# A two-layer MetaFormer block on one core: chains of VectorE in turns, schedules in portions, the k maximum in two parts, beta behind the Gram product, a fourth class

**Profile.** One profiled execution on the slowest core, in us unless ns is written; L12 is line 12 of the kernel. 1 busy time (PEld: TensorE's weight loads), 2 busy tenths in 40 slices (PEclk: granted clock), 3 DMA queues, 4 the chain that ended last, 5 costly groups with the idle time before them and its releaser, 6 DMA issues.

```text
span 504.2 us, 11542 instructions
## 1 busy us (share of the span) xinstructions
PE 410.9 (81%) x3104; PEld 380.2 (75%) x3104; DVE 294.6 (58%) x1073; ACT 229.9 (46%) x501; POOL 307.3 (61%) x358
## 2 busy tenths in 40 slices
PE   5988687168999999999667577735989999999990
PEld 2676376167999999999537467734879999999990
DVE  5965976977433333338898468897753333333652
ACT  2864656164455455454344412204635554554540
POOL 6321476777777777764462004777777777777550
PEclk9999989669999999999969678666999999999996
DMA  7910011323233233373094000132423323446525
GB/s 236 339 38 0 2 43 50 95 69 88 74 103 92 80 97 107 107 239 124 33 307 110 1 1 26 48 92 59 107 70 99 96 80 86 110 105 221 195 79 177
DMA packets 40939, 51.47 MB, mean 102 GB/s; under 512 B 7888, under 2 KB 28752, under 8 KB 40752
## 3 DMA queue, kind: packets, MB, share of 16 engines
q1 hardware_dynamic: 32240, 32.90, 23.5%
q0 software_dynamic: 8640, 17.84, 10.4%
HBM read 28.79 MB, written 21.92 MB: 101 GB/s over the span
## 4 chain that ended last, share of the span: by engine, by line
PE 54%; DVE 35%; issue 5%; DMA 2%; DVEq 1%; ACT 1%; POOL 0%; SPq 0%; POOLq 0%
PE psum L976 23%; PE psum L990 22%; DVE stats L1106 5%; PE psum L963 3%; DVE xn L1141 2%; DVE x_sb L1211 2%; DVEq L1419 1%; PE psum L916 1%; DVE w_tile L1422 1%; DVE ln_t L1097 1%; DVE ln_t L1098 1%; DVE rstd L1099 1%; DMA qkv<-result 1%; DVE qkv L1398 1%; DVE x_sb L1401 1%
## 5 line engine op out<-in xcount | busy, mean ns | idle before, releaser
L605 POOL DMA_INDIRECT result<-qkv x142 | 139.5, 982 | 59.8 <-ACT qkv L751 32.2
L976 PE MATMUL psum<-xg_t,w_tile 128*128 128x128 f32 x1136 | 155.2, 281 | 19.8 <-DVE xg_t L1421 18.4
L594 POOL DMA_INDIRECT slot_x<-xn,slot x128 | 127.0, 993 | 67.7 <-issue 33.4
L976 PEld LDWEIGHTS psum<-xg_t,w_tile 128*128 128x128 f32 x1136 | 141.4, 196 | 24.0 <-DVE xg_t L1421 22.5
L990 PE MATMUL psum<-w_sb,h_t 128*128 x1136 | 152.5, 278 | 0.2
L990 PEld LDWEIGHTS psum<-w_sb,h_t 128*128 128x128 f32 x1136 | 139.2, 193 | 1.4 <-issue 0.6
L745 ACT ACTIVATE h_t<-psum 128x512 f32<-128x512 f32 x142 | 84.8, 597 | 98.7 <-PE psum L976 96.1
L1421 DVE COPY xg_t<-psum 128x128 f32<-128x128 f32 x142 | 41.3, 291 | 148.5 <-PE psum L963 131.2
L751 ACT ACTIVATE qkv<-psum,qkv 128x128 f32<-128x128 f32 x142 | 52.3, 368 | 46.2 <-PE psum L990 45.3
L1422 DVE COPY w_tile<-w_sb 128x512 f32 x142 | 62.8, 442 | 0.4 <-issue 0.4
L656 ACT ACTIVATE xn<-x_sb,shift,rstd 128x128 f32<-128x128 f32 x72 | 29.7, 482 | 35.3 <-DVE shift L1129 35.3
(11 more groups left out here) (224 smaller groups left out, 459.8 us busy)
## 6 DMA issues: line engine op xcount, KB each, us to landing
qkv<-slot_x SPq DMA_DIRECT2D x142, 65.0 KB, 1.9
qkv<-result SPq DMA_DIRECT2D x16, 512.0 KB, 5.1
w_sb<-in_L_ffn_W SPq DMA_DIRECT2D x2, 2048.0 KB, 11.2
result<-qkv POOLq DMA_INDIRECT x142, 2.4
slot_x<-xn,slot POOLq DMA_INDIRECT x128, 2.4
out<-x_sb SPq DMA_DIRECT2D x8, 256.0 KB
slot_x<-empty SPq DMA_DIRECT2D x16, 65.0 KB, 2.1
x_sb<-in_x SPq DMA_DIRECT2D x1, 1024.0 KB, 8.0
```

Of the source, the lines that this page charges most:

```text
L594: nc.gpsimd.indirect_dma_start(slot_x[l], bass.IndirectOffsetOnAxis(ap=slot[:, k, t:t + 1], axis=0), xn[:, t, :], None).then_inc(dispatche ...
L605: nc.gpsimd.indirect_dma_start(result[l], bass.IndirectOffsetOnAxis(ap=xg.bitcast(I32)[:, n % RING, AIM:AIM + 1], axis=0), y[:, n % RING, ...
L976: last = nc.tensor.matmul(bank[2 + o][:, t * P:(t + 1) * P], w1_tile[:, o, t * P:(t + 1) * P], xg_t[:, o, :], start=True, stop=True)
```

**Old kernel.**

| | before |
|---|---|
| median of 3 runs | 506.4 us (506.39 to 507.83) |
| profiled execution, own time | 505.92 us |
| its span in the trace | 504.2 us |
| mean granted clock of TensorE | 0.906 |
| busy TensorE, VectorE, ScalarE, GpSimd | 410.9, 294.6, 229.9, 307.3 us |
| instructions of VectorE | 1073 |
| chain that ended last | TensorE 54%, VectorE 35%, issue 5% |

**Task.**

```python
x = x + conv(ln_c(x), w_qkv, w_out, b_out)   # linear attention: k's softmax over 256 pixels of an image, 8 heads
t = tokens(x)                                # 4096 tokens of 128 channels
t = t + moe(ln_t(t), Wr, W1, W2)             # 8 experts, top 2, gelu, gates from a softmax of all logits
x = image(t)
x = x + whiten(ln_c(x), gamma, beta)         # below
t = tokens(x)
t = t + moe(ln_t(t), Wg, W1, W2)             # 8 experts, top 2, silu, gates from a softmax of the two logits

def whiten(f, gamma, beta):                  # 4 groups of 32 channels
    f = f - mean(f)
    cov = (1 - EPS) * f @ f.T / (N - 1) + EPS * eye
    sig, P = cov / trace(cov), eye
    for _ in range(3):
        P = (3 * P - P @ P @ P @ sig) / 2
    return (P / sqrt(trace(cov))) @ f * gamma + beta
```

**Change tried.** Generators take the place of straight sequences on VectorE: `link` issues an instruction, yields, and waits for it only when it is resumed, and `together` resumes several chains in turn. Expert choice and scale, slots and gates, and scale and centring run together. The reciprocal square root has 8 links in place of 11, and in whitening it stands between the iterations. The maximum of k is taken in two parts for group 1 as it was for group 0. Level 0 is scheduled after the attention of group 1 (layer 0) or beside the second route (layer 1); the other levels are scheduled in the slot loop, five steps after each slot from the third on, and the last route's slots and gates follow slot 1. The last level has four classes, and the results of seven blocks are loaded ahead of the last give-back. ScalarE normalises blocks 0 to 3 before whitening, the provisional centre comes from block 0 alone, results are combined one step a slot from slot 58, and beta is added once the Gram product is done.

```diff
...
 
-LEVELS = 4
-LEVEL_TILES = TILES // LEVELS
-LEVEL_BLOCKS = LEVEL_TILES // BLK
+LEVEL_TILES = ((8, 8, 8, 8), (8, 8, 8, 8))
+CLASS_ENDS = (((8,), (16,), (16, 24), (16, 24, 28, 32)), ((8,), (16,), (16, 24), (16, 24, 28, 32)))
...
+RESULTS = tuple((((0, 4), LEVEL_STARTS[l][-1] + E), ((4, 6), TOPK * 24 + E - 1), ((6, 7), TOPK * 28 + E - 1))
+                for l in range(LAYERS))
...
-COMBINE = ((0, 4), (4, 6), (6, 8))
-CENTRE_BLOCKS = 3
-COMBINE_AT = 63
-LATE_NORM_AT = 5
+CENTRE_BLOCKS = 1
+COMBINE_AT = (58, 58)
+STEPS_PER_SLOT = 5
+EARLY_STORES = 4
+LATE_NORM_AT = 2
 WARM_BEFORE_SLOTS = (0, 12)
-GIVE_BACK_AMONG = ((12, 13, 14, 15), tuple(range(16)))
+GIVE_BACK_AMONG = (((), (), (12, 13, 14, 15), tuple(range(16))), ((), (), (12, 13, 14, 15), tuple(range(16))))
...
-         ("whiten",): [Norm(0, 6, dve=2, act=2), Norm(6, 8, dve=2, act=2)],
+         ("whiten",): [Norm(0, 4, act=BLK), Norm(4, 8, dve=2, act=2)],
...
-                    for blocks, last in ((range(*COMBINE[0]), FIRST_DONE), (range(*COMBINE[1]), SECOND_DONE)):
-                        if s == min(last + RING, SLOTS - 1):
-                            wait_returned(sp, l, last - 1)
-                            load_results(l, blocks)
+                    for blocks, done in RESULTS[l]:
+                        if s == done + RING:
+                            wait_returned(sp, l, done - 1)
+                            load_results(l, range(*blocks))
                     load_slot(l, s)
+                for blocks, done in RESULTS[l]:
+                    if done + RING >= SLOTS:
+                        wait_returned(sp, l, done - 1)
+                        load_results(l, range(*blocks))
...
-                    for b in range(*COMBINE[0]):
+                    for b in range(EARLY_STORES):
                         store_out(b)
                 wait_returned(sp, l, SLOTS - 1)
-                load_results(l, range(*COMBINE[2]))
+                load_results(l, range(BLOCKS - 1, BLOCKS))
...
                     pool.wait_ge(affine_loaded, 48)
+                    pool.wait_ge(gram_done, 1)
                     for b in range(BLOCKS):
                         wait_normed(pool, ("whiten",), b)
                         add_bias(b, beta_sb)
...
-            def rsqrt(y, v, v_half, bits, t):
-
-
-                then(nc.vector.tensor_scalar(bits, v.bitcast(I32), 1, None, ALU.logical_shift_right))
-                then(nc.vector.tensor_scalar(y.bitcast(I32), bits, -1.0, RSQRT_GUESS, ALU.mult, ALU.add))
-                for n in range(3):
-                    then(nc.vector.tensor_tensor(t, y, y, ALU.mult))
-                    then(nc.vector.tensor_tensor(t, t, v_half, ALU.mult))
-                    last = nc.vector.scalar_tensor_tensor(y, t, 1.5, y, ALU.add, ALU.mult)
-                    if n < 2:
-                        then(last)
-                return last
+            def link(instruction, steps=1):
+
+                step.inc(instruction)
+                done = step.n
+                for _ in range(steps):
+                    yield
+                dve.wait_ge(dve_step, done)
+
+            def together(*chains):
+
+                chains = list(chains)
+                while chains:
+                    for chain in tuple(chains):
+                        if next(chain, chain) is chain:
+                            chains.remove(chain)
+                    yield
+
+            def run(pieces):
+                for _ in pieces:
+                    pass
+
+            def rsqrt(y, v, v_cubic, v_half, t, q, ready=None):
+
+
+
+                yield from link(nc.vector.tensor_scalar(y.bitcast(I32), v.bitcast(I32), -0.5, RSQRT_GUESS, ALU.mult, ALU.add))
+                yield from link(nc.vector.tensor_tensor(t, y, y, ALU.mult))
+                yield from link(nc.vector.tensor_tensor(t, t, v_cubic, ALU.mult))
+                yield from link(nc.vector.scalar_tensor_tensor(q, t, -10.0 / 3.0, t, ALU.add, ALU.mult))
+                yield from link(nc.vector.scalar_tensor_tensor(y, q, 5.0, y, ALU.add, ALU.mult))
+                yield from link(nc.vector.tensor_tensor(t, y, y, ALU.mult))
+                yield from link(nc.vector.tensor_tensor(t, t, v_half, ALU.mult))
+                last = nc.vector.scalar_tensor_tensor(y, t, 1.5, y, ALU.add, ALU.mult)
+                if ready is None:
+                    yield from link(last)
+                else:
+                    last.then_inc(ready, 1)
...
                 nc.vector.tensor_scalar(var_half, var, -0.5, None, ALU.mult)
-                last = rsqrt(rstd_n, var, var_half, ln_i[:, tiles], msum)
-                if conv:
-                    last.then_inc(conv_scale_ready, 1)
-                else:
-                    then(last)
+                yield from rsqrt(rstd_n, var, mdif, var_half, msum, m2, conv_scale_ready if conv else None)
...
-                then(nc.vector.tensor_tensor_scan(counts.rearrange("p e i -> p (e i)"),
+                yield from link(nc.vector.tensor_tensor_scan(counts.rearrange("p e i -> p (e i)"),
...
+                steps = 1 + quota * width // 200
...
+                yield from link(nc.vector.tensor_tensor(take[:, 0:width], high, low, ALU.subtract))
+                yield from link(nc.vector.tensor_tensor_scan(ends[:, 1:width + 1], ones[0:1, 0:width], take[:, 0:width], 0.0,
+                                                             ALU.mult, ALU.add))
...
+                over = passed[:, 0:quota, 0:width]
+                yield from link(nc.vector.tensor_tensor(over, positions.unsqueeze(2).to_broadcast(wide),
+                                                        ends[:, 1:width + 1].unsqueeze(1).to_broadcast(wide), ALU.is_ge), steps)
+                yield from link(nc.vector.tensor_reduce(passed_sum[:, 0:quota], over, AX.X, ALU.add), steps)
+                step.inc(nc.vector.tensor_scalar(passes[:, 0:quota], passed_sum[:, 0:quota], float(width - 1), None, ALU.min))
+                yield from link(nc.vector.tensor_tensor(over, over, change[:, 0:width].unsqueeze(1).to_broadcast(wide), ALU.mult),
+                                steps)
+                yield from link(nc.vector.tensor_reduce(moved[:, 0:quota], over, AX.X, ALU.add), steps)
+                nc.vector.scalar_tensor_tensor(chunk_row[:, slots_of], positions, offset[:, 0:1],
+                                               moved[:, 0:quota], ALU.add, ALU.add)
+                nc.vector.tensor_scalar(expert[:, slots_of], passes[:, 0:quota], E - 1, None,
+                                        ALU.bitwise_and).then_inc(scheduled, 1)
...
-            def last_route(l):
+
+            def last_route_begins(l, *others):
 
                 r = len(ROUTE_TILES[l]) - 1
                 first, n = route_tiles(l, r)
-                if l:
-                    second_logits(r)
-                run(pick_experts(l, r))
                 for b in range(BLOCKS - 1 if l == 0 else first // BLK, BLOCKS):
                     tile_stats(slice(BLK * b, BLK * (b + 1)))
-                find_scale(slice(first, first + n), LN_T_EPS)
+                run(together(pick_experts(l, r), find_scale(slice(first, first + n), LN_T_EPS), *others))
                 find_gaps(l, r)
-                find_slots(l, r)
-                find_gates(l, r)
+
+            def last_route_ends(l):
+
+                r = len(ROUTE_TILES[l]) - 1
+                run(together(find_slots(l, r), find_gates(l, r)))
...
-                last_route(l)
-                levels, combining = itertools.chain(schedule(l, 2), schedule(l, 3)), combine_blocks(l, range(0, COMBINE[1][1]))
+                levels = itertools.chain(*(schedule(l, j) for j in range(1, LEVELS[l])))
+                first, second = combine_blocks(l, range(0, 4)), combine_blocks(l, range(4, BLOCKS - 1))
+                combining = itertools.chain(first, second)
+                last_route_begins(l)
                 dve.wait_ge(experts_loaded[l], 32)
                 for s in range(SLOTS):
                     n = l * SLOTS + s
                     o = n % 2
-                    if s in LEVEL_STARTS:
-                        dve.wait_ge(scheduled, l * LEVELS + LEVEL_STARTS.index(s) + 1)
+                    if s in LEVEL_STARTS[l]:
+                        wait_scheduled(dve, l, LEVEL_STARTS[l].index(s))
                     e = dve.value_load(expert[0:1, s:s + 1], min_val=0, max_val=E - 1)
                     dve.wait_ge(xg_turn_done, n + 1)
                     nc.vector.tensor_copy(xg_t[:, o, :], bank[o][:, 0:P]).then_inc(xg_t_ready, 1)
                     nc.vector.tensor_copy(w1_tile[:, o, :], w1_sb[:, e, :]).then_inc(w1_tile_ready, 1)
-                    next(levels, None)
-                    if s >= COMBINE_AT:
+                    if s == 1:
+                        last_route_ends(l)
+                    elif s > 1:
+                        for _ in range(STEPS_PER_SLOT):
+                            next(levels, None)
+                    if s >= COMBINE_AT[l]:
```

(172 more changed lines are left out.)

159 lines of the change are left out of this document (70 added, 89 removed).

**Forecast.** VectorE's short dependent operations were taken to bound three stretches outside the expert slots; gains of 1, 11, 7, 1, up to 19 and 2.5 us, less 5 us for GpSimd's slack, left 36 us: 470 us, 458 to 483 in 8 of 10.

**Effect.** New time over old: 0.975, so faster.

The changed kernel takes 494.5 us (median of 4 runs, 493.2 to 496.2), beside 506.9 us for the kernel before in the same comparison: ratio 0.975 [0.972, 0.978]. It is faster by 12.4 us; the forecast was 36 us.

What follows compares the result with a forecast made beforehand.

Steps and rivals of the forecast that it cites:

- 12 us up to layer 0's slots: Before layer 0's slots: 1 us at the first norms, 11 us from chains taking turns, freer attention, later slots and gates.
- Minus 5 us for GpSimd's slack: Both layers' slots: GpSimd's issue chain moves only some 4 us forward, slots starting 12 us earlier use its slack; 5 us off.
- 1 us won in whitening: Whitening, between the layers: 1 us saved, one term of the sum over VectorE's dependent chains.
- 7 us up to the Gram product: Between the layers: 7 us, one block fewer waiting for last results, ScalarE taking tiles whose normalisation crawls beside GpSimd's beta.
- up to 19 us in layer 1's routing and first slots: Layer 1's routing and first slots: up to 19 us saved; VectorE was busy 47.16 of 55 us in routing.
- 2.5 us at the end: Kernel's end: 2.5 us; the load of the last results takes 5.37 us for two blocks and then carries one.
- The strongest way to a slower kernel: Slot loop: scheduling portions and copies lift VectorE's slot above 1.9 us, slots wait for GpSimd; 509 us; slower given 0.04.

Runs made afterwards that it cites:

- run 147: Not a follow-up run: in "slots that run 147 to 149 us", run is a verb and the figures are how long a layer's slots last.

**Why the forecast of 36 us became 12.4.**

The forecast rested on two steps: VectorE's dependent chains bound the stretches outside the slots, and slots that begin earlier would lose only 5 us, in both layers together, because GpSimd's issues cannot begin as much earlier. The first held, for the most part. The second had the right mechanism and the wrong size, and it is the main cause of the miss: what the changed kernel won ahead of the slots, it gave back inside them, **17.7 us from slot 10 to the last, 8.5 in layer 0 and 9.2 in layer 1**. That is 12.7 us more than the 5 us forecast, more than half of the 24 us that are missing.

GpSimd's issues are behind it. In each layer it issues 64 dispatches (stores that send a tile's tokens to their experts' rows) and 71 give-backs (stores that return a slot's results), one per 1.27 us: 171 us for slots that run 147 to 149 us. A slot's load needs the buffer that the give-back 20 slots earlier frees. In layer 0 the change started this chain of issues 2.5 us earlier, where the forecast had some 4, and the tenth slot 14.2 us earlier, where it had 12. With layer 1's give-backs taken from GpSimd and issued as direct stores from ScalarE's queue, layer 1 from slot 10 on took 116.7 us instead of 125.8 (116.6 before the change), the stretch from the last product to the end 10.6 instead of 11.6, and the kernel 484.5 us instead of 494.5. That run changed the engine and the form of the store together, so it shows that GpSimd's queue was the bound in layer 1, not what an indirect store from another engine would do. For layer 0 the same cause is argued from the same wait.

The Trainium skill, "Perfetto Trace Analysis", section "DMA Optimizations", says that where an engine looks busy making descriptors, spreading DMAs over the engines that can issue them may help. The run with direct stores from ScalarE's queue agrees, by 10.0 us.

Step by step:

- *12 us up to layer 0's slots.* 10.4 us came before the first expert product, and 3.8 more in the first ten slots. The inner reasoning was too simple: two chains in turn did save VectorE's 4 us in the first route, but k's maximum behind it waited for TensorE and ScalarE, which had worked beside the old scale, and about 1.7 us was left. More came where VectorE really ended last: 2.8 us in attention of the second half, 5.9 us from there over the last route to the first product.
- *Minus 5 us for GpSimd's slack.* This is the step that failed. In layer 0 of the kernel before, slot 25's load was issued at 150.13 us, landed at 152.30 and was needed at 156.34, so 4.0 us were to spare. On SyncE's queue eight fills (stores of empty rows behind each expert's list) stand ahead of that load, and ahead of them a load that needs GpSimd's fifth give-back. Slots moved 14.2 us forward and the fills 2.9 us (140.71 to 137.77): 11.3 − 4.0 is some 7 us late, and the trace shows a wait of 6.6 us. Behind this idle time TensorE ran its products at about the lower of its two clock levels (granted clock 0.76 from 142 to 156 us), which cost another 2.2 us in two slots. Layer 1 repeats the wait with 5.8 us.
- *The fills were not the cause.* Put five slots earlier, they left the kernel at 495.7 us, with the wait spread over later slots. A ring of 23 slot buffers instead of 20 gave 498.0 us, where 481 to 485 had been expected if GpSimd binds: in layer 0 the wait moved to slots around 40 and to VectorE's combining of results. Neither gives GpSimd fewer issues.
- *1 us won in whitening.* It lost 3.7 us. The forecast saw that tiles normalise slowly beside the addition of beta, but not that moving the addition behind the Gram product puts it beside VectorE's next dependent chain. Operations of 128x128 that take 0.28 to 0.29 us alone took 1.03 to 1.25 us while GpSimd added 128x512 in 1.29 us each; a reduction of one operand stayed at 0.28. Without beta the kernel took 489.6 us; with beta added as soon as a block is normalised, ahead of the end of the Gram product, 495.5. At the kernel's end beta costs about 5 us in either place; leaving it out started layer 1's slots 8.3 us earlier, and these then took 4.9 us longer, 2.3 of it in the wait at slot 25 (8.1 us instead of 5.8).
- *7 us up to the Gram product, up to 19 us in layer 1's routing and first slots, 2.5 us at the end.* They measured 4.8, 13.4 and 1.7. Each was there and smaller than the busy time of VectorE suggested.
- *The strongest way to a slower kernel*, portions of scheduling that lift VectorE's slot above TensorE's 1.9 us, did not come: in layer 1, once GpSimd was relieved, slot 10 and the 60 after it took 116.7 / 61 = 1.91 us each, with the portions in place.

The forecast's gains of 41.5 us ahead of the deduction met 34.2 us, and a loss of 3.7 us in whitening, where 1 us was to be won; the deduction of 5 us met 17.7 us. The two runs that each take away one loss give an estimate: 494.5 − 4.9 (beta) − 10.0 (layer 1's give-backs) is 479.6 us, and with 8.5 us for layer 0's slots 471. Those edits together were not run, nor was GpSimd relieved in layer 0, nor beta added where VectorE has nothing to do; so this sum is not shown. The two losses also hang together: without beta 4.9 us came back in layer 1's slots, so with GpSimd relieved there beta may be worth more than 4.9 us.

The Trainium skill, "SBUF — State Buffer", section "Who interferes with whom", says that a VectorE instruction with two inputs in SBUF contends with a GpSimd instruction that reads SBUF, and that a tensor_reduce does not. The trace agrees: 0.29 to 1.23 us for the two-input operation on the covariance, 0.28 and 0.29 us for the reduction.

**What to carry to other kernels.**

Before pricing an earlier start, find the chain that the start does not move, and measure from the trace how late its result may come: when it lands against when it is needed, at its tightest point. Here that was 4 us for slots that moved 14 us, and moving the queued copies or adding buffers shifted the wait without making the kernel faster; of the runs made, only the one with fewer issues on the bounding engine took the wait away. A piece of work on GpSimd that disturbs VectorE is not removed by putting it beside another chain of VectorE.

**What the runs showed of the hardware.**

- Back to back, an indirect DMA of 128 rows occupied GpSimd for 0.97 us with a gap of 0.30 us, whether it sent or returned; 135 in a row are 171 us, more than TensorE's work of a layer (138 us in layer 1's slots).
- Fills whose row is read from a register came out of SyncE's queue one per 1.1 to 1.4 us, eight with the reading of their rows in 9.3 us (136.93 to 146.27), and the slot load queued behind them was issued at 147.17.
- VectorE's 128x128 operations of two operands in SBUF that started while GpSimd added ended 0.15 us after the addition then running (273.18 us after 273.03, 274.45 after 274.30, 276.94 after 276.79): they took 1.03 to 1.25 us instead of 0.29. One that started where one addition gave way to the next kept its 0.29 us (271.62 to 271.91).
